# Graph layers on one core: three-part bf16 gathers and queries, destinations broadcast by DMA, two-step segment maxima, and neighbour blocks turned on TensorE

**Profiler page.** How to read it: one execution, slowest core, us unless ns; L and a number is a source line. 1 busy time by engine, 2 the same in 40 slices (tenths; PEclk the granted TensorE clock), 3 DMA queues, 4 the chain that set the end, 5 groups by cost and what they waited for, 6 DMA issues and landing times. The chain is left out here.

```text
span 4216.3 us, 77285 instructions
## 1 busy us (share of the span) xinstructions
PE 3373.9 (80%) x15062; PEld 2137.3 (51%) x15063; DVE 3101.6 (74%) x6431; ACT 1710.1 (41%) x4220; POOL 1859.1 (44%) x1890
## 2 busy tenths in 40 slices
PE   3999998688888972887888878688888878769797
PEld 2555554344444451755555555465555545449744
DVE  4777776776666637299999999739999999862366
ACT  0677776366666632333333332133333333223201
POOL 1777775377666500255555553025555555300000
PEclk8999999899999996899889898698888898869999
DMA  1444444244444401355444443044444444300294
GB/s 50 154 152 155 158 157 141 72 154 150 143 143 143 138 26 39 113 140 136 128 134 132 126 137 89 18 130 135 132 129 131 131 132 129 87 25 18 58 286 106
DMA packets 244750, 501.57 MB, mean 119 GB/s; under 512 B 113793, under 2 KB 140630, under 8 KB 244502
## 3 DMA queue, kind: packets, MB, share of 16 engines
q0 software_dynamic: 106496, 330.67, 28.8%
q1 hardware_dynamic: 134496, 165.40, 11.6%
q10 hardware_dynamic: 3510, 3.20, 0.2%
HBM read 368.55 MB, written 110.11 MB: 114 GB/s over the span
## 5 line engine op out<-in xcount | busy, mean ns | idle before, releaser
L1322 POOL DMA_INDIRECT rows<-dram_kv,index x832 | 913.4, 1098 | 319.1 <-issue 234.4
L627 PE MATMUL bank<-src_onehot_a,dst_onehot_a 128*128 128x512 fp8e4 (+1 forms) x3640 | 840.8, 362 | 0.0
L1381 PE MATMUL bank<-rows,edge_node 128*128 128x264 f32 x1664 | 631.9, 467 | 129.0 <-DVE acc L1548 128.2
L639 PE MATMUL bank<-rows,onehot_a 128*128 128x257 f32 (+1 forms) x1664 | 542.6, 408 | 153.6 <-DVE acc L733 127.4
L733 DVE TENSOR_TENSOR acc<-bank,acc 128x257 f32 (+1 forms) x832 | 352.7, 424 | 424.5 <-PE bank L639 384.4
L1345 PE MATMUL bank<-queries,node_edge 128*128 x1664 | 613.1, 456 | 48.5 <-DVE s L1466 12.2
L603 POOL DMA_INDIRECT rows<-in_x,index x416 | 450.6, 1083 | 159.4 <-issue 116.2
L627 PEld LDWEIGHTS bank<-src_onehot_a,dst_onehot_a 128*128 128x128 bf16 x3640 | 348.2, 99 | 339.5 <-issue 21.2
L603 POOL DMA_INDIRECT rows<-dram_x,index x416 | 432.3, 1039 | 159.2 <-issue 116.5
L639 PEld LDWEIGHTS bank<-rows,onehot_a 128*128 128x128 f32 x1664 | 289.6, 193 | 342.7 <-DVE acc L733 242.6
L1345 PEld LDWEIGHTS bank<-queries,node_edge 128*128 128x128 f32 x1664 | 315.7, 218 | 242.9 <-issue 218.4
(11 more groups left out here) (254 smaller groups left out, 4591.2 us busy)
## 6 DMA issues: line engine op xcount, KB each, us to landing
dram_edge_counts<-row_counts SPq DMA_DIRECT2D x104, 800.0 KB
rows<-dram_edge_counts SPq DMA_DIRECT2D x25, 800.0 KB, 4.7
rows<-dram_kv,index POOLq DMA_INDIRECT x832
dram_kv<-kv_out SPq DMA_DIRECT2D x50, 260.0 KB, 2.0
rows<-in_x,index POOLq DMA_INDIRECT x416
rows<-dram_x,index POOLq DMA_INDIRECT x416
dram_x<-x SPq DMA_DIRECT2D x50, 128.0 KB, 1.7
fresh<-dram_segment_bias SPq DMA_DIRECT2D x104, 32.0 KB
```

What stands on the lines that cost most here:

```text
L627: mm = pe.matmul(counts(c), dst_onehot[:, ring, n, :], src_onehot[:, ring, n, :].bitcast(F8)[:, edges(c)], start=c in ON_DVE and n == 0, s ...
L639: pe.matmul(part, onehot[:, j // HG, j % HG, :], t.rows[:, slot, j, 0:cols], start=True, stop=True, skip_group_check=True).then_inc(part_d ...
L1322: pool.indirect_dma_start(t.rows[:, slot, j, :], None, d.kv, bass.IndirectOffsetOnAxis(t.index[:, slot, j:j + 1], 0)).then_inc(gathered[sl ...
L1381: pe.matmul(t.ps[3 + j % 2][:, 0:W], onehot[:, slot, j, :], t.rows[:, slot, j, 0:W], start=True, stop=True).then_inc(part_done, 1)
```

**Timings so far.**

| what | value |
|---|---|
| median of 3 runs | 4218.57 us |
| profiled execution, its time and its span | 4218.31 us, span 4216.3 us |
| busy share of the span | PE 80%, DVE 74%, POOL 44%, ACT 41% |

**Computes.**

```python
def _ga_layer(h, src, dst, Wq, Wk, Wv, Wo, g, b):        # L2, run twice
    q = (h @ Wq).reshape(n, H, DK); k = ...; v = ...
    e = jnp.sum(q[dst] * k[src], axis=-1) / np.sqrt(DK)
    m = jax.ops.segment_max(e, dst, num_segments=n)
    a = jnp.exp(e - m[dst])
    z = jax.ops.segment_sum(a, dst, num_segments=n)
    msg = v[src] * (a / (z[dst] + 1e-09))[:, :, None]
    agg = jax.ops.segment_sum(msg, dst, num_segments=n).reshape(n, H * DV)
    return _layer_norm(agg @ Wo + h, g, b)
...
# L0, L1: agg = segment_sum(x[src], dst); mean = agg / max(count, 1); dense layers
# L3: neighbor_sums = segment_sum(w1x[src2], dst2) over the edges in both directions
x = _layernorm(x + _L0_gnn_ref(x, edge_index, 3125, ...))
x = _layernorm(x + _L1_gnn_ref(x, edge_index, ...))
x = _layernorm(x + _L2_gnn_ref(x, src, dst, ...))      # two _ga_layer, then an MLP
x = _layernorm(x + _L3_gnn_ref(x, edge_index_t, ...))
```

**Patch.**

- `aggregate`: the rows to gather are stored as three bf16 parts (high, middle, low; 1,536 bytes in place of 1,024), split by ScalarE and GpSimd in `build_tables` (input) and `dense0` (its output). Three bf16 matmuls take the place of one f32 matmul, and odd pairs sum in a second place in the bank of the last count chunk.
- `attend`: the queries too are three bf16 parts, split in `project`. The transposed one-hots are no longer made on TensorE and copied by ScalarE; the destinations of a batch are broadcast to all partitions by DMA, and VectorE compares them with the partition number. Segment maxima: masks made in `build_tables` give the maximum of each pair's first and last segment, a short scan chains these over the batch, and two scans over 64 rows of 128 take the results as their limits.
- `neighbour_sums`: the columns of the count table come by a plain DMA in pieces of 256 bytes, ScalarE casts them to f32, TensorE turns them block by block, and VectorE adds from the bank.

```diff
--- before.py
+++ after.py
...
-
-            sp.wait_ge(bias_copied, CH)
+            for n in range(5):
+                sp.wait_ge(low_ready, n + 1)
+                sp.dma_start(d.x_parts.rearrange("(b p) f -> p b f", p=P)[:, n * PIECE:(n + 1) * PIECE, :],
+                             x_parts[:, n % 2, :, :]).then_inc(parts_stored[n % 2], 16)
...
+                sp.dma_start(d.dst_rows[c * P * P:(c * P + n) * P].rearrange("(k e) -> k e", e=P),
+                             dst_rows[0:n, c, :]).then_inc(stored, 16)
+            sp.wait_ge(masks_ready, CH)
+            for c in range(CH):
+                n = min(P, K - c * P)
+                sp.dma_start(d.masks[c * P:c * P + n, :, :], masks[0:n, c, :].unsqueeze(1).to_broadcast([n, H, ROW])
+                             ).then_inc(stored, 16)
+                sp.dma_start(d.links[c * P * 2:(c * P + n) * 2].rearrange("(k e) -> k e", e=2),
+                             links[0:n, c, :]).then_inc(stored, 16)
+            sp.wait_ge(parts_stored[0], 3 * 16)
+            sp.wait_ge(parts_stored[1], 2 * 16)
+            sp.wait_ge(stored, 3 * CH * 16)
...
+            for n in range(5):
+                part = x_parts[:, n % 2, :, :].bitcast(BF16)
+                rest = x_rest[:, n % 2, :, :]
+                pool.wait_ge(high_ready, n + 1)
+                if n >= 2:
+                    pool.wait_ge(low_ready, n - 1)
+                pool.tensor_tensor(rest, x_rows(n), part[:, :, 2 * D:3 * D], ALU.subtract).then_inc(rest_ready, 1)
+                pool.wait_ge(middle_ready, n + 1)
+                pool.tensor_tensor(rest, rest, part[:, :, D:2 * D], ALU.subtract).then_inc(last_rest_ready, 1)
...
                 dve.tensor_scalar(bias_rows[0:m, c, :], t.ps[5 + c % 2][0:m, 0:P], -BIG, None,
                                   ALU.mult).then_inc(bias_copied, 1)
+                dve.wait_ge(bias_copied, c + 1)
+                fresh, to_first, to_last = masks[0:m, c, 0:P + 1], masks[0:m, c, P + 1:2 * P + 1], masks[0:m, c, 2 * P + 1:ROW]
+                dve.memset(masks[0:m, c, 0:1], 0.0)
+                dve.memset(masks[0:m, c, P:P + 1], 0.0)
+                done(dve.tensor_copy(masks[0:m, c, 1:P], bias_rows[0:m, c, 1:P]))
+                dve.tensor_tensor_scan(to_last[:, ::-1], fresh[:, 1:P + 1][:, ::-1], fresh[:, 1:P + 1][:, ::-1], 0.0,
+                                       ALU.min, ALU.min)
+                done(dve.tensor_tensor_scan(to_first, fresh[:, 0:P], fresh[:, 0:P], 0.0, ALU.min, ALU.min))
+                dve.tensor_copy(links[0:m, c, 0:1], bias_rows[0:m, c, 0:1])
+                done(dve.tensor_copy(links[0:m, c, 1:2], to_first[:, P - 1:P]))
+                dve.sem_inc(masks_ready, 1)
...
-        onehot = ctx.enter_context(nc.sbuf_tensor(f"onehot_{phase}", [P, 2, HG, P], F32))
+        onehot = ctx.enter_context(nc.sbuf_tensor(f"onehot_{phase}", [P, 2, HG, P], BF16))
...
-        part = t.ps[0][:, 0:cols]
+        def part(j):
+            return t.ps[0][:, 0:cols] if j % 2 == 0 else t.ps[1 + SHARED][:, P:P + cols]
...
-                    pool.indirect_dma_start(t.rows[:, slot, j, 0:width], None, table,
+                    pool.indirect_dma_start(t.rows[:, slot, j, 0:3 * width // 2], None, table,
...
-                    if in_loop(i) or k >= 1:
+                    two_back(pe, added, k)
+                    if j == G - 1:
+                        pe.wait_ge(merged, (i + 1) * len(ON_DVE))
+                    parts = t.rows[:, slot, j, :].bitcast(BF16)
+                    sums = part(j)
+                    pe.matmul(sums, onehot[:, j // HG, j % HG, :], parts[:, 2 * width:2 * width + cols],
+                              start=True, stop=False, skip_group_check=True)
+                    pe.matmul(sums[:, 0:width], onehot[:, j // HG, j % HG, :], parts[:, width:2 * width],
+                              start=False, stop=False, skip_group_check=True)
+                    pe.matmul(sums[:, 0:width], onehot[:, j // HG, j % HG, :], parts[:, 0:width],
+                              start=False, stop=True, skip_group_check=True).then_inc(part_done, 1)
+                    if j < 5:
+                        count(i, slot, j)
+                    if j == G - 2:
                         pe.wait_ge(added, k)
-                    pe.matmul(part, onehot[:, j // HG, j % HG, :], t.rows[:, slot, j, 0:cols],
-                              start=True, stop=True, skip_group_check=True).then_inc(part_done, 1)
-                    if j < NC:
-                        count(i, slot, j)
+                        count(i, slot, SHARED)
+                        count(i, slot, 5)
             over_batches(pe, step)
 
...
                     k = i * G + j
-                    if not isinstance(k, int) or k >= 1:
-                        at = place(k - 1)
-                        add(k - 1, at)
+                    if not isinstance(k, int) or k >= 2:
+                        at = place(k - 2)
+                        add(k - 2, j, at)
                     if j <= TILES and (in_loop(i) or i < NBATCH - 1):
                         find_ends(i + 1, (slot + 1) % SLOTS, j)
-                    if j == 2 and (in_loop(i) or i >= 1):
-                        merge(i - 1, (slot - 1) % SLOTS, 6)
                     if j == 3:
                         merge(i, slot, 1)
                     if j == 5:
                         merge(i, slot, 3)
+                    if j == 7:
+                        merge(i, slot, SHARED)
             over_batches(dve, step, last=True)
-            add(K - 1, place(K - 1))
-            merge(NBATCH - 1, (NBATCH - 1) % SLOTS, 6)
...
         @block.gpsimd
         def _(pool):
-            pool.wait_ge(mean_ready, NB)
-            pool.memset(t.acc[:, :], 0.0)
+            def step(b, par):
+                if started(b):
+                    pool.wait_ge(mean_ready, b + 1)
+                    pool.memset(t.acc[:, bass.ds(b * W, W)], 0.0)
+                if started(b, 4):
+                    o = b - 4
+                    pool.wait_ge(high_ready, o + 1)
+                    if o >= RING:
+                        pool.wait_ge(low_ready, o - RING + 1)
+                    pool.tensor_tensor(x1_rest[:, o % RING, :], t.x[:, o * D:(o + 1) * D], parts[:, o % RING, 2 * D:3 * D],
+                                       ALU.subtract).then_inc(rest_ready, 1)
+                if started(b, 5):
+                    o = b - 5
+                    pool.wait_ge(middle_ready, o + 1)
...
+                    act.wait_ge(rest_ready, o + 1)
+                    act.copy(parts[:, o % RING, D:2 * D], x1_rest[:, o % RING, :]).then_inc(middle_ready, 1)
+                if started(b, 4):
+                    o = b - 4
+                    act.wait_ge(norm.normed, o + 1)
+                    if o >= RING:
+                        act.wait_ge(stored[o % RING], o // RING * 16)
+                    act.copy(parts[:, o % RING, 2 * D:3 * D], t.x[:, o * D:(o + 1) * D]).then_inc(high_ready, 1)
...
                 if started(b, 1):
                     o, q = b - 1, 1 - par
-                    dve.wait_ge(query_done, o + 1)
-                    dve.tensor_scalar(t.q[:, bass.ds(o * D, D)], t.ps[2 + q][:, 0:D], 1.0, None,
-                                      ALU.mult).then_inc(query_kept, 1)
+                    dve.wait_ge(high_ready, o + 1)
+                    two_back(dve, low_ready, o)
+                    dve.tensor_tensor(q_rest[:, q, :], t.ps[2 + q][:, 0:D], part(o, 2), ALU.subtract
+                                      ).then_inc(rest_ready, 1)
...
-            pool.memset(t.acc[:, :], 0.0)
+            def step(b, par):
+                if started(b):
+                    pool.memset(t.acc[:, bass.ds(b * W, W)], 0.0)
+                if started(b, 2):
+                    o = b - 2
+                    pool.wait_ge(middle_ready, o + 1)
+                    pool.tensor_tensor(q_rest[:, par, :], q_rest[:, par, :], part(o, 1), ALU.subtract
+                                       ).then_inc(last_rest_ready, 1)
...
+                    act.wait_ge(query_done, o + 1)
+                    act.copy(part(o, 2), t.ps[2 + q][:, 0:D]).then_inc(high_ready, 1)
...
+                if started(b, 2):
+                    o = b - 2
+                    act.wait_ge(rest_ready, o + 1)
+                    act.copy(part(o, 1), q_rest[:, par, :]).then_inc(middle_ready, 1)
+                if started(b, 3):
+                    o, q = b - 3, 1 - par
+                    act.wait_ge(last_rest_ready, o + 1)
+                    act.copy(part(o, 0), q_rest[:, q, :]).then_inc(low_ready, 1)
+            over_bins(act, step, lag=3)
...
         onehot = sb("edge_node", [P, SLOTS, G, P])
-        onehot_t = sb("node_edge", [P, 2, HG, P])
+        dst_rows = ctx.enter_context(nc.sbuf_tensor(f"dst_rows{layer}", [P, 2, G * P], BF16))
...
+            def load_dst(i, par):
+                if in_loop(i) or i >= 2:
+                    sp.wait_ge(node_edge_ready, i - 1)
```

(252 more changed lines are left out.)

203 lines of the change are left out of this document (131 added, 72 removed).

**Predicted.** Stages were summed separately between barriers: VectorE bounds attention, GpSimd the aggregations, TensorE the neighbour sums. 4218 - 140 - 60 + 95 + 45 gave about 4155 us; predicted 4150 us, between 4040 and 4240.

**After the run.** The kernel now needs 6.7% more time.

The changed kernel took 4501.84 us (median of 4 runs, 4496.93 to 4506.63) against 4217.17 us (4215.15 to 4219.9) before: ratio 1.0674, 95% interval 1.0656 to 1.0693, so 6.7% slower. The profiled execution has a span of 4504.9 us, 288.6 us more than before.

The account below looks back on a forecast made before the run.

Parts of the forecast that it names:

- Splitting into parts, 45 us by a guess: Table building, first dense layer and both projections: splitting and storing masks lengthen them, guessed at 45 us together.
- Attention, 140 us saved: Both attention layers, limited by VectorE: cheaper scans leave 1.5 us a batch, about 140 us saved over 104 batches.
- new round trips to TensorE: Attention: deduction from the 1.5 us a batch saved, leaving about 140 us over 104 batches.
- Neighbour sums, 95 us lost: Neighbour sums, bound by TensorE: 625 new turns at 0.15 us each, about 95 us lost.
- Second aggregation, 60 us saved: Second aggregation: cheaper sums and the second place remove GpSimd's wait for TensorE, 22 of 200 us; about 60 us saved.
- The forecast of a slower kernel: Attention: VectorE waits on TensorE four times a batch; neighbour sums double; about 4270 us, chance 0.16 for slower.

**Why the prediction was wrong.**

4150 us was forecast, between 4040 and 4240, and 4501.84 us was measured. The forecast took off 140 us for the attention and 60 for the second aggregation, and added 95 us for the neighbour sums and 45 for splitting into parts. The main cause of the slowdown is a ring of waits in the two query projections, which took 166 us each in place of 80; next come the neighbour sums, with 115 us. Together they lost 287 us; the other losses, 54 us, and the gains, 50 us, nearly cancel, and the span grew by 288.6 us. The gains that should have outweighed the losses were mostly not there.

- **Splitting into parts, 45 us by a guess: this step failed.** Table building, the first dense layer and both projections lost 24.0, 11.9, 86.0 and 86.1 us, 208 us together. The guess had no working, and the new waits were not followed. In the projection the remainder of a bin's queries has one of two places, and VectorE may write it only when ScalarE has copied the low part of two bins before; ScalarE does that last in its step, and VectorE's next input copy stands behind that wait. So the bins, which had overlapped, went one after another, 6.6 us each instead of 3.2. With a place for every bin and all copies kept, the projections took 87.0 and 85.2 us and the kernel 4353.7 us. TensorE's granted clock of 0.78 there (1.00 before) was a result: it waited, and with a place for every bin the clock was 1.00 again. What was left of the added work costs 5 to 7 us a projection; with table building and the first dense layer that makes 48 us, so without the ring the guess would have been met, by luck rather than by working.
- **Attention, 140 us saved: the work fell as forecast, the time did not.** VectorE's work fell from 188 to 170 us in 200, about 1.7 us a batch, where 1.5 was forecast. But both attentions together gained 23 us, because its gaps grew from 11.8 to 30.2 us in 200. The forecast looked for new round trips to TensorE. What came was nearer: after a wait for its own small results, VectorE's sequencer began only then to load the address of the next sum, and 0.72 us a batch lay bare behind one step, 0.32 us behind another. With that load moved ahead of the small steps, the attentions took 813.8 and 816.6 us, 125 us together below the kernel before and near the forecast. The granted clock stayed at 0.76 in that run (0.77 without the edit), so a slow TensorE was not what hid this part of the gain. The Trainium skill, "Advanced Engine Details and Errata", Sequencer Loop, says that the sequencer queues engine instructions and executes control instructions itself; the trace agrees, with 0.72 us of engine idle time in which only the sequencer has records.
- **Neighbour sums, 95 us lost: right in kind, too small.** 115 us were lost. The forecast counted the turns alone, 625 of 0.15 us. What was missing is the round of a piece through its one bank: turns, VectorE's add of 0.69 us, and back, 1.51 us, longer than TensorE's work. With half of each add left out the round was 1.30 us and the stage 24 us shorter; the 91 us that stayed are near the forecast, and hold 29.0 us of waits for ScalarE's casts that it did not count. The turns themselves were cheaper than forecast: the next matmul begins 0.47 us after the first of four, so 625 turns cost some 73 us by this estimate. The pieces of 256 bytes were not the cause: with whole rows of the same bytes the stage took 260.9 us instead of 264.7. The Trainium skill, "TensorE: Matmul & The Clock Gate", PE-mode transpose, gives about 275 ns for one turn of 128x128 in bf16 in a kernel's context; a turn in f32 has 289 ns in this trace, but four in a row have 0.63 us together, so the duration of one is not what a turn costs in a row.
- **Second aggregation, 60 us saved: mis-sized.** It gained 27.7 us, and the first one, for which nothing was forecast, lost 18.3 us. The forecast took GpSimd's wait for TensorE, 22 us in a stretch of 200, as the rate of the whole stage and let it vanish. Over the stage it was 50.6 us and 31.4 us stayed; in the first stage, where there had been next to none, 24.3 us of it appeared. What stayed comes once in four batches, and so did 41 of the 50.6 us before: at each new round of its loop VectorE stands still, after the change for 4.2 to 5.3 us in both stages, before it for 3.4 to 4.1 us in the second and 0.9 us in the first. Over ten rounds that grew by 36 us in the first and 13 us in the second. The stop begins with VectorE's branch back to the top of the loop: behind it the trace has no new record of VectorE for 2.8 to 3.6 us (before: 2.7 to 3.5 us in the second stage, 0.2 us in the first). No run isolated this. The Trainium skill, "Runtime: NRT & Kernel Launch", Instruction fetch mechanics, says that a taken branch to a target outside the loaded pages stalls for a fetch of instructions; the gaps once a round fit it, but do not show it.
- **The forecast of a slower kernel** named the neighbour sums, stretched to double, and VectorE's waits for TensorE in the attention, at 4270 us. The neighbour sums did grow from 149.6 to 264.7 us; the larger cause, the ring in the projections, it did not name.

With a place for every remainder in the projections, the early address load in the attention and the old neighbour sums together, the kernel took 4139.96 us, 0.9815 of the kernel before (0.9799 to 0.9831). So the causes named here carry the outcome; the remaining 24 us of table building and 12 us of the first dense layer were not taken apart.

**What to carry to other kernels.**

Price a new pipeline stage by the ring that its waits close, not by its instructions: walk from each wait on a reused place to the engine that frees it, and on to what stands behind the wait in the waiting engine's order; with a place for every step this stage took about half the time (87.0 us in place of 165.8); how few places would do was not tried. When a long operation is cut into small dependent ones, ask also what the engine's sequencer has to do right after each wait on itself, and move address loads ahead of them. An engine's busy time that falls while its period stays says that the gaps have taken over.

**What the runs showed of the hardware that was not expected.**

- VectorE's reading of one address, with its register arithmetic and waits, left a bare gap of 0.72 us behind a wait on itself, more than a multiply of 128x512 took (0.69 us).
- The new scans over 64 rows of 128 took 0.47 us each. Over 8 rows, 512 elements had taken 1.26 us and 1024 2.28 us, which makes 2 ns an element and 0.24 us besides, so about 0.5 us for 128 by estimate: the time went with the length of a row, and eight times the rows cost nothing.
- GpSimd issued gathers of 1,536 bytes a row in 1025 ns, and of 1,024 bytes in 1035 ns.
- At its branch back to the top of a loop VectorE stopped for 2.8 to 3.6 us in both aggregations after the change, while in the same loops ScalarE had its next record after 0.2 us and GpSimd after 0.1 us; in the first aggregation before, VectorE needed 0.2 us too. What decides it is open.
